# Two layer normalisations and a ball projection fused into one block, and a final pairwise sum moved from GpSimd to accumulating transfers, in a four-stage transformer kernel

## The chip, the cores and the metric

The kernel runs on one core of a Trainium2 chip. The metric is the device time of one execution in microseconds. Three runs of the kernel before gave a median of 1933.87 us (1932.71 to 1935.06). TensorE is called PE here, VectorE DVE, ScalarE ACT, GpSimd POOL and SyncE SP; SP issues nearly all transfers.

## The reference

An activation x of 2048 rows by 256 columns, float32, goes through four sublayers, each followed by `x = layernorm(x + f(x))` without gain or bias and with epsilon 1e-5:

1. causal attention with rotary embedding, 16 heads of width 128;
2. the ball projection, cut to what matters:

```python
out = einsum('bln,nk->blk', x, weight) * scale          # weight 256x256, scale 256
v_norm = maximum(norm(out, axis=-1, keepdims=True), 1e-7)
out = out * (tanh(v_norm) / (v_norm + 1e-7))
o_norm = maximum(norm(out, axis=-1, keepdims=True), 1e-7)
out = out * minimum(0.99 / o_norm, 1.0)
```

3. sliding-window attention (window 64), 16 query heads on 4 key/value heads;
4. a mixture of 16 experts (top 4 per row, at most 128 rows per expert, inner width 176), plus a shared expert of inner width 352. Each row's expert outputs, weighted, are summed and added to the shared output.

## The kernel before

The activation lives on the chip as `Y`: 16 tiles of 128 rows by 256 columns, float32. A float32 product is made of three products of halves (high by high, high by low, low by high), so each stage needs the transposed activation as `xT_hi` and `xT_lo`. Each stage is a block in which all five engines run their own instruction lists and meet only through semaphores; between two blocks all engines meet. PSUM has eight banks: `S` four, `TP` three, `PV` one.

The stretch that the change touches first lies between the two attentions and consists of three blocks:

- `norm_stage` "norm0" (lines 163 to 228). The 16 tiles go in four groups of four. DVE takes the statistics of all four groups (per group four `bn_stats` L163, four `bn_aggr` L166, one add of epsilon L169), ACT takes each group's root (L209), and DVE then inverts it (L174) and normalises the four tiles (L177). PE transposes a pair of tiles into one bank of `TP` (four transposes, L228), ACT copies the bank to `xT_hi` (L202), and DVE subtracts to get `xT_lo` (L183). Three banks are in use in turn.
- `ball_projection` (lines 882 to 974). PE makes the product of each pair of tiles (12 matmuls, L928) in a bank of `TP`; DVE multiplies it by the scale into `ball_out` in SBUF (L949); ACT squares and sums each tile (L938). Only when all 16 tiles are summed do root and tanh follow for all rows at once (L940, L942), on DVE the nine short steps to the factor (L953 to L970), and at last 16 operations `Y = out * factor + Y` (L973).
- `norm_stage` "norm1": the same as norm0. During it SP loads the first weights of the window attention (L1087 to L1092), and POOL splits them into halves (L1099, L1101).

Block by block, `meanwhile` is the call that lets a stage hand its first loads (`loads`) and splits (`splits`) to the block ahead of it.

The second place is the end of the expert stage. The outputs of the even experts are added row by row into the DRAM tensor `routed[0]`, those of the odd ones into `routed[1]`, by one indirect accumulating transfer per expert, which POOL issues (L1559); an expert's transfer waits for the one before it on the same tensor. When both tensors are complete, SP reads them back in four groups of tiles each, 512 KB a transfer, into `y_even` and `y_odd` (L1541); POOL adds the two (L1580), two tiles an operation; DVE adds the sum to `Y` (L1862), takes the statistics (L1865 to L1870), ACT the root (L1727), DVE inverse and offset (L1872, L1874), ACT normalises (L1730), and SP stores the group (L1544). Ahead of that DVE has added the shared expert's output to each tile (L1752) as PE delivers it (L1600).

## Time and profile before

| quantity | value |
|---|---|
| median of three runs | 1933.87 us |
| profiled execution, its own time | 1933.23 us |
| its span, first to last instruction | 1931.2 us |
| mean granted TensorE clock over the span | 0.967 |
| PE busy | 1785.3 us, 92% of the span |
| DVE busy | 1530.3 us, 79% |
| ACT busy | 1313.7 us, 68% |
| POOL busy | 1241.9 us, 64% |

The busy times are sums over the whole program. The first attention ends at about 1294 us, norm0, ball projection and norm1 fill the time up to about 1360 us, the window attention follows until about 1743 us, and the expert stage ends the kernel. A granted clock of 1.00 is the upper level of TensorE's clock (2.4 GHz), one of 0.50 the lower (1.2 GHz).

### The profile page before, as it was taken

What the parts mean: (1) busy time and instruction counts of PE and PEld (TensorE: products, weight loads), DVE (VectorE), ACT (ScalarE), POOL (GpSimd) and SP (SyncE); (2) the same over time, 40 slices, a digit from 0 to 9 for tenths busy, and PEclk for the clock granted to TensorE, in tenths of its full rate; (3) what the DMA queues carried; (4) which work ended last, traced back from release to release, by engine and by line L of the source; (5) the groups of instructions that cost most, each with busy time, mean ns of one, the idle gap of its engine ahead of it and who ended that gap; (6) DMA issues with size and microseconds to landing.
All of it is one profiled execution on the core that took longest, in us unless ns stands there. A gap on an engine that the chain in (4) does not pass through costs nothing. (4 is left out here: it accounts for less than half of the span.)

```text
span 1931.2 us, 35849 instructions
## 1 busy us (share of the span) xinstructions
PE 1785.3 (92%) x11920; PEld 1581.0 (82%) x11920; DVE 1530.3 (79%) x3293; ACT 1313.7 (68%) x2671; POOL 1241.9 (64%) x916
## 2 busy tenths in 40 slices
PE   5999999999999999999999999964899999997884
PEld 4888888988888889898888888854799989986453
DVE  4888889889888898898898988977566667665845
ACT  3778788788888887888888878853455545552122
POOL 3888888888888898888988988841132323210153
PEclk8999999999999999999999999986899999997997
DMA  3778788797787877977978778650111110107165
GB/s 106 138 143 165 139 157 149 150 161 133 149 157 141 161 142 151 163 138 144 166 144 159 142 144 166 130 99 31 50 30 52 38 33 21 23 11 247 30 135 145
DMA packets 625912, 230.80 MB, mean 120 GB/s; under 512 B 577128, under 2 KB 597832, under 8 KB 625736
## 3 DMA queue, kind: packets, MB, share of 16 engines
q1 hardware_dynamic: 622664, 224.41, 58.2%
q0 software_dynamic: 3072, 4.20, 1.3%
q8 instruction: 92, 1.51, 0.3%
q14 instruction: 84, 0.69, 0.1%
HBM read 33.75 MB, written 10.49 MB: 23 GB/s over the span
## 5 line engine op out<-in xcount | busy, mean ns | idle before, releaser
L543 POOL TENSOR_TENSOR l_halves<-l_probs,l_halves 128x1024 f16<-128x1024 f32 (+7 forms) x384 | 601.5, 1581 | 63.9 <-ACT l_halves L719 62.9
L818 DVE TENSOR_REDUCE l_pT_lo<-l_turned 128x1024 fp32r<-128x1024 f16 (+1 forms) x320 | 351.3, 1106 | 45.5 <-DMA l_turned<-l_halves 29.6
L643 PE MATMUL PV<-l_pT_hi,l_v_hi 128*128 128x256 f32 (+1 forms) x1152 | 325.7, 283 | 7.5 <-ACT l_pT_hi L731 4.9
L719 ACT ACTIVATE l_halves<-l_probs 128x1024 f16<-128x1024 f32 (+7 forms) x384 | 307.8, 806 | 31.3 <-DMA l_turned<-l_halves 27.4
L644 PE MATMUL PV<-l_pT_lo,l_v_hi 128*128 128x256 f32 (+1 forms) x1152 | 326.5, 283 | 0.0
L645 PE MATMUL PV<-l_pT_hi,l_v_lo 128*128 128x256 f32 (+1 forms) x1152 | 325.6, 283 | 0.0
L731 ACT ACTIVATE l_pT_hi<-l_turned 128x1024 fp32r<-128x1024 f16 (+1 forms) x320 | 302.6, 966 | 11.6 <-PE PV L645 10.6
L710 ACT ACTIVATE l_probs<-S,l_neg_max 128x1024 f32<-128x1024 f32 (+6 forms) x256 | 229.7, 897 | 31.6 <-DVE l_neg_max L805 26.4
L799 DVE TENSOR_REDUCE l_part_max<-S 128x1 f32<-128x1024 f32 (+6 forms) x256 | 241.3, 948 | 3.5 <-PE S L627 3.1
L1156 POOL TENSOR_TENSOR l_probs<-l_probs,l_row_inv 128x512 f32<-128x512 f32 x64 | 66.6, 1041 | 275.6 <-DVE l_row_inv L1364 275.6
L643 PEld LDWEIGHTS PV<-l_pT_hi,l_v_hi 128*128 128x128 f32 x1152 | 221.5, 192 | 12.7 <-ACT l_pT_hi L731 5.9
L644 PEld LDWEIGHTS PV<-l_pT_lo,l_v_hi 128*128 128x128 f32 x1152 | 221.6, 192 | 3.3
L645 PEld LDWEIGHTS PV<-l_pT_hi,l_v_lo 128*128 128x128 f32 x1152 | 221.4, 192 | 0.0
L527 POOL TENSOR_TENSOR l_direct<-l_direct,l_swapped 128x512 f32<-128x512 f32 x128 | 165.0, 1293 | 86.0 <-DMA l_swapped<-l_crossed 85.5
L623 PE MATMUL S<-l_qk_hi 128*128 128x512 f32 (+3 forms) x448 | 177.9, 397 | 3.0 <-POOL l_qk_lo L532 2.0
L532 POOL TENSOR_TENSOR l_qk_lo<-l_direct,l_qk_hi 128x512 fp32r<-128x512 f32 x128 | 164.7, 1293 | 17.0 <-ACT l_qk_hi L696 17.0
L625 PE MATMUL S<-l_qk_hi,l_qk_lo 128*128 128x512 f32 (+3 forms) x448 | 164.9, 368 | 0.0
L624 PE MATMUL S<-l_qk_lo,l_qk_hi 128*128 128x512 f32 (+3 forms) x448 | 163.2, 364 | 0.0
L1326 ACT ACTIVATE l_probs<-l_masked,l_neg_max 128x128 f32<-128x128 f32 x256 | 99.9, 391 | 76.9 <-DVE l_neg_max L1375 76.9
L597 PE MATMUL TP<-xT_hi,l_w_both 128*128 128x512 f32 x384 | 138.4, 409 | 5.6 <-issue 3.0
L799 DVE TENSOR_REDUCE l_part_max<-TP 128x1 f32<-128x1024 f32 (+3 forms) x128 | 104.5, 816 | 28.7 <-PE TP L625 27.7
L710 ACT ACTIVATE l_probs<-TP,l_neg_max 128x1024 f32<-128x1024 f32 (+3 forms) x128 | 101.7, 795 | 31.0 <-DVE l_neg_max L807 11.2
(277 smaller groups left out, 4990.5 us busy)
## 6 DMA issues: line engine op xcount, KB each, us to landing
l_swapped<-l_crossed SPq DMA_DIRECT2D x256, 128.0 KB, 2.6
l_swapped<-in_wqkv SPq DMA_DIRECT2D x16, 384.0 KB, 3.0
l_turned<-l_halves SPq DMA_TRANSPOSE x384, 4.2
moe_wgu<-in_w_gu SPq DMA_DIRECT2D x16, 352.0 KB
routed<-moe_zeros SPq DMA_DIRECT2D x8, 512.0 KB, 7.5
l_late_hi<-l_v_hi SPq DMA_DIRECT2D x28, 128.0 KB, 2.3
l_late_lo<-l_v_lo SPq DMA_DIRECT2D x28, 128.0 KB, 2.4
moe_wdown<-in_w_down SPq DMA_DIRECT2D x16, 176.0 KB
```

The lines of the kernel that those rows point to most:

```text
L527: pool.tensor_tensor(direct[:, n % 2, :], direct[:, n % 2, :], swapped[:, n % 2, :], ALU.add).then_inc(rotated, 1)
L543: pool.tensor_tensor(halves[:, n % HALVES, 0:m, 1, :], probs[:, n % 3, 0:m * P].rearrange("p (n c) -> p n c", c=P), halves[:, n % HALVES, ...
L623: pe.matmul(to, qk_hi[:, 0, q], qk_hi[:, 1, keys], start=True, stop=False)
L625: last = pe.matmul(to, qk_lo[:, 0, q], qk_hi[:, 1, keys], start=False, stop=not final)
L643: pe.matmul(PV[:, cols], v_hi[:, k, :], hi, start=(k == 0), stop=False)
L644: pe.matmul(PV[:, cols], v_hi[:, k, :], lo, start=False, stop=False)
L645: last = pe.matmul(PV[:, cols], v_lo[:, k, :], hi, start=False, stop=(k == 2 * j + 1))
L710: act.activation(probs[:, n % 3, 0:piece_blocks(i, p) * P], scores_of(i, p), ACT.Exp, bias=neg_max[:, i:i + 1], accum_out=part_sum[:, i, p ...
L719: act.activation(halves[:, n % HALVES, 0:m, 0, :], probs[:, n % 3, 0:m * P].rearrange("p (n c) -> p n c", c=P), ACT.Copy).then_inc(halved_ ...
L731: act.activation(pT_hi[:, CHUNKS.index((j, g)) % 2, 0:m, :], turned[:, SHARES.index((j, g // 2)) % 3, start:start + m, 0, :, :].rearrange( ...
L799: dve.tensor_reduce(part_max[:, i, p:p + 1], scores_of(i, p), AX.X, ALU.max, negate=True).then_inc(part_max_done, 1)
L818: dve.tensor_reduce(pT_lo[:, CHUNKS.index((j, g)) % 2, 0:m, :], turned[:, SHARES.index((j, g // 2)) % 3, start:start + m, 1, :, :].rearran ...
```

## The change

The three blocks between the attentions become one, `ball_stage`, which the window attention calls as its `meanwhile`. In it:

- the scale is multiplied into the weight on POOL before the weight is split, so `ball_out` and its 8 scalings are gone; the product of pair g stays in a PSUM bank of its own (`S` 0 to 3, `PV`, `TP` 0 to 2), and the squares (ACT) and the final `Y = product * factor + Y` (DVE) read it there;
- the normalising of tiles moves from DVE (L177) to ACT (`Identity` with scale and bias, as at L1730), for which DVE computes an offset per group after the inverse;
- groups of tiles follow each other through all steps in an order written out per engine; the length of the rows, tanh and factor are computed in two halves of eight tiles;
- the loads and splits of the window attention's first weights follow at once behind those of the ball projection, in the same block;
- the second normalisation transposes into the four banks of `S`.

At the end of the kernel the even sums are read as before into one buffer `y`, from the time when `routed[0]` is complete; then POOL, when `routed[1]` is complete and a group of `y` has landed, issues a transfer that adds `routed[1]`'s group onto `y` in SBUF. DVE adds `y` to `Y` by `scalar_tensor_tensor` (times 1.0, plus) instead of `tensor_tensor`. Some semaphores of the end are now shared with the earlier normalisations.

```diff
-        meanwhile(loads=loads, splits=splits)
-        block = ctx.enter_context(nc.Block())
+            pool.tensor_tensor(w_raw[:, :, :], w_raw[:, :, :], scale_all[:, :].unsqueeze(1).to_broadcast([P, KT, D]), ALU.mult).then_inc(w_scaled, 1)
...
+            splits(pool)
...
+            turn(0, 0)
+            turn(0, 1)
+            turn(0, 2)
+            turn(0, 3)
+            project(0)
+            project(1)
+            turn(0, 4)
+            turn(0, 5)
+            project(2)
+            turn(0, 6)
+            turn(0, 7)
+            for g in range(3, PAIRS):
+                project(g)
+            for g in range(PAIRS):
+                turn(1, g)
...
+            for c in range(GROUPS):                       # ACT
+                root(0, c)
+                if c >= 1:
+                    normalise(0, c - 1)
+                if c >= 2:
+                    high(0, 2 * (c - 2))
+                    high(0, 2 * (c - 2) + 1)
+            normalise(0, 3)
+            for g in range(4, PAIRS):
+                high(0, g)
+            for half in range(2):
+                for t in range(8 * half, 8 * half + 8):
+                    square(t)
+                length(half)
+            for c in range(GROUPS):
+                root(1, c)
+                normalise(1, c)
+                if c >= 1:
+                    high(1, 2 * (c - 1))
+                    high(1, 2 * (c - 1) + 1)
+            high(1, PAIRS - 2)
+            high(1, PAIRS - 1)
...
+            for c in range(GROUPS):                       # DVE
+                variance(0, c)
+                if c >= 1:
+                    inverse(0, c - 1)
+                if c >= 2:
+                    low(0, 2 * (c - 2))
+                    low(0, 2 * (c - 2) + 1)
+            inverse(0, 3)
+            for g in range(4, PAIRS):
+                low(0, g)
+            into_ball(0)
+            add(range(8))
+            variance(1, 0)
+            variance(1, 1)
+            into_ball(1)
+            add(range(8, 12))
+            inverse(1, 0)
+            add(range(12, 16))
+            inverse(1, 1)
+            variance(1, 2)
+            low(1, 0)
+            low(1, 1)
+            variance(1, 3)
+            inverse(1, 2)
+            low(1, 2)
+            low(1, 3)
+            inverse(1, 3)
+            for g in range(4, PAIRS):
+                low(1, g)
...
-            for n in range(2):
-                sp.wait_ge(added[n], 16 * E // 2)
+            sp.wait_ge(added[0], 16 * E // 2)
             for c in range(GROUPS):
-                for of, y in zip(routed, (y_even, y_odd)):
-                    sp.dma_start(y[:, PER * c:PER * (c + 1), :], rows(of)[:, PER * c:PER * (c + 1), :]).then_inc(y_in[c], 16)
+                group = slice(PER * c, PER * (c + 1))
+                sp.dma_start(y[:, group, :], rows(routed[0])[:, group, :]).then_inc(y_in[c], 16)
...
+            pool.wait_ge(added[1], 16 * E // 2)
             for c in range(GROUPS):
-                pool.wait_ge(y_in[c], 32)
-                for t in range(PER * c, PER * (c + 1), 2):
-                    pool.tensor_tensor(y_even[:, t:t + 2, :], y_even[:, t:t + 2, :], y_odd[:, t:t + 2, :], ALU.add).then_inc(paired, 1)
+                group = slice(PER * c, PER * (c + 1))
+                pool.wait_ge(y_in[c], 16)
+                pool.dma_start(y[:, group, :], rows(routed[1])[:, group, :], accum_op=ALU.add).then_inc(paired[c], 16)
...
+                dve.wait_ge(paired[c], 16)
                 for t in range(PER * c, PER * (c + 1)):
-                    dve.wait_ge(paired, t // 2 + 1)
                     dve.wait_ge(s_added, t + 1)
-                    dve.tensor_tensor(Y[:, t, :], Y[:, t, :], y_even[:, t, :], ALU.add).then_inc(summed, 1)
+                    dve.scalar_tensor_tensor(out=Y[:, t, :], in0=Y[:, t, :], scalar=1.0, in1=y[:, t, :],
+                                             op0=ALU.mult, op1=ALU.add).then_inc(summed, 1)
```

In this list `turn` is the transposing of a pair, `project` the 12 matmuls of a pair, `high` and `low` the making of `xT_hi` and `xT_lo`, `square` the squares of one tile, `length` root and tanh of a half, `into_ball` the nine short steps, `add` the final operation per tile, `variance`, `root`, `inverse` and `normalise` the steps of the normalisation per group; the first argument is 0 for the normalisation ahead of the ball projection and 1 for the one behind it. A `turn(0, g)` from g = 3 on waits for `low` of the pair that held the bank. The two comments naming an engine are added here.

## Rows read from the trace of the kernel before

**Rows 1.** Page, busy tenths of the span in 40 equal slices

```profile
PE   5999999999999999999999999964899999997884
```

**Rows 2.** Windows: length, each engine's busy time (instructions), granted clock, DMA share, GB/s

```profile
1293.00:1313.20 20.20, 6.92 (x32) 5.12 (x32) 18.87 (x66) 6.88 (x13) 2.40 (x3) 0.66 0.07 20
1313.20:1338.00 24.80, 13.16 (x96) 12.99 (x96) 13.69 (x33) 9.00 (x35) 0.00 (x0) 0.78 0.00 1
1338.00:1359.90 21.90, 8.28 (x33) 6.07 (x33) 20.22 (x64) 6.88 (x13) 6.96 (x8) 0.50 0.19 66
1905.10:1931.20 26.10, 0.00 (x0) 0.00 (x0) 19.24 (x61) 9.12 (x20) 8.19 (x6) 0.54 0.46 151
```

**Rows 3.** Timeline of DVE, 1286 to 1372: start, length, operation, idle before it

```profile
1294.00 1.41 DVE L163 BATCH_NORM_STATS2 norm_stats<-Y 128x6 f32<-128x256 f32 x4 [0.32 <-PEq L372]
...
1295.79 1.40 DVE L163 BATCH_NORM_STATS2 norm_stats<-Y 128x6 f32<-128x256 f32 x4
...
1326.70 0.69 DVE L949 TENSOR_TENSOR ball_out<-TP,ball_scale_all 128x512 f32<-128x512 f32 x1 [0.74 <-PE TP L928]
...
1330.21 0.18 DVE L960 TENSOR_TENSOR ball_factor<-ball_tanh,ball_inv 128x16 f32<-128x16 f32 x1 [0.93 <-ACT ball_tanh L942]
...
1331.55 6.42 DVE L973 SCALAR_TENSOR_TENSOR Y<-ball_out,ball_factor,Y 128x256 f32<-128x256 f32 x16
...
1343.71 1.57 DVE L169 TENSOR_SCALAR norm_var_eps<-norm_moments 128x4 f32<-128x4 f32 x1
...
1358.70 0.69 DVE L183 TENSOR_TENSOR xT_lo<-TP,xT_hi 128x512 fp32r<-128x512 f32 x1 [0.61 <-ACT xT_hi L202]
```

**Rows 4.** Timeline of ACT, 1286 to 1372

```profile
1303.61 0.60 ACT L202 ACTIVATE xT_hi<-TP 128x512 fp32r<-128x512 f32 x1 [1.88 <-PE TP L228]
...
1317.24 0.42 ACT L938 ACTIVATE ball_squares<-ball_out 128x256 f32<-128x256 f32 x1 [4.78 <-DVE ball_out L949]
...
1317.65 0.40 ACT L938 ACTIVATE ball_squares<-ball_out 128x256 f32<-128x256 f32 x1
...
1328.59 1.28 ACT L942 ACT_TABLE_LOAD   x1
```

**Rows 5.** Timeline of PE, 1286 to 1372

```profile
1354.25 1.09 PE L228 MATMUL TP<-ident,Y 128*128 128x128 f32 x4 [0.22 <-DVE xT_lo L183]
...
1359.86 0.55 PE L1192 MATMUL TP<-l_wkv_hi,xT_hi 128*128 128x256 f32 x1 [1.83 <-PEq L101]
```

**Rows 6.** Windows around the projection's matmuls, columns as in rows 2

```profile
1313.00:1315.00 2.00, 1.50 (x7) 1.53 (x8) 0.18 (x1) 0.00 (x0) 0.00 (x0) 0.50 0.00 0
...
1320.00:1326.00 6.00, 6.00 (x52) 6.00 (x51) 2.96 (x5) 3.66 (x17) 0.00 (x0) 1.00 0.00 0
```

**Rows 7.** Timeline of DVE, 1840 to 1932

```profile
1905.09 3.55 DVE L1862 TENSOR_TENSOR Y<-Y,moe_y_even 128x256 f32<-128x256 f32 x4
...
1918.03 1.43 DVE L1862 TENSOR_TENSOR Y<-Y,moe_y_even 128x256 f32<-128x256 f32 x4
...
1925.54 0.16 DVE L1874 SCALAR_TENSOR_TENSOR moe_offset<-moe_moments,moe_rstd 128x4 f32<-128x4 f32 x1
```

**Rows 8.** Timeline of ACT, 1840 to 1932

```profile
1925.73 2.07 ACT L1730 ACTIVATE Y<-Y,moe_offset,moe_rstd 128x256 f32<-128x256 f32 x4 [0.44 <-DVE moe_offset L1874]
```

**Rows 9.** Timeline of POOL, 1840 to 1932

```profile
1892.81 1.55 POOL L1559 DMA_INDIRECT routed<-moe_e_out,moe_token  x1 [1.17 <-DMA routed<-moe_e_out,moe_token]
```

**Rows 10.** DMA, 1876 to 1897: queue, packets, MB, share of 16 engines; issues, us to landing

```profile
q0 software_dynamic: 1153, 1.05, 44.7%
...
moe_y_even<-routed SPq DMA_DIRECT2D x1, 512.0 KB, 3.9
routed<-moe_e_out,moe_token POOLq DMA_INDIRECT x8, 3.8
```

**Rows 11.** DMA, 1889 to 1897, GB/s in 40 slices of 0.2 us

```profile
GB/s 0 0 0 0 0 0 36 77 97 113 184 113 31 5 0 0 82 108 102 184 144 36 0 0 0 0 0 0 0 41 72 102 123 149 123 41 5 0 0 41
```

**Rows 12.** DMA, 1896 to 1916, columns as in rows 10

```profile
q1 hardware_dynamic: 4477, 4.45, 68.3%
```

More of the change, by code:

```diff
@@ L879, in _, with ball_stage @@
                 turn(h, aheads_of(h))
-def ball_projection(nc, core, weight, scale, xT_hi, xT_lo, meanwhile):
-    Y, TP = core.Y, core.TP
+def ball_stage(nc, core, weight, scale, xT_hi, xT_lo, loads, splits):
+    Y, TP, S, PV, ident = core.Y, core.TP, core.S, core.PV, core.ident
+    GROUPS, PER = 4, TILES // 4
+    STEPS = 9
     with ExitStack() as ctx:
@@ new lines, in normalise, with high @@
+            def normalise(nth, c):
+                act.wait_ge(offset_done, at(nth, GROUPS, c + 1))
+                for t in range(PER * c, PER * (c + 1)):
+                    act.activation(Y[:, t, :], Y[:, t, :], ACT.Identity, bias=offset[:, t:t + 1], scale=rstd[:, t:t + 1]).then_inc(tile_ready, 1)
+            def high(nth, g):
+                act.wait_ge(turned, at(1 + nth, PAIRS, g + 1))
+                cols = slice(2 * P * g, 2 * P * (g + 1))
+                act.activation(xT_hi[:, :, cols], turned_of(nth, g).rearrange("p (k c) -> p k c", k=KT), ACT.Copy).then_inc(hi_done, 1)
@@ L971, in _, with variance @@
-            dve.wait_ge(step, 9)
-            for t in range(TILES):
-                dve.scalar_tensor_tensor(out=Y[:, t, :], in0=out[:, t, :], scalar=factor[:, t:t + 1], in1=Y[:, t, :],
-                                         op0=ALU.mult, op1=ALU.add)
+            def variance(nth, c):
+                tiles, group = range(PER * c, PER * (c + 1)), slice(PER * c, PER * (c + 1))
+                if nth == 1:
+                    dve.wait_ge(added, PER * (c + 1))
+                for t in tiles:
+                    dve.bn_stats(stats[:, t, :], Y[:, t, :]).then_inc(statistics, 1)
+                for n, t in enumerate(tiles):
+                    dve.wait_ge(statistics, at(nth, 2 * TILES, 2 * PER * c + n + 1))
+                    dve.bn_aggr(moments[:, t, :], stats[:, t, :]).then_inc(statistics, 1)
+                dve.wait_ge(statistics, at(nth, 2 * TILES, 2 * PER * (c + 1)))
+                dve.tensor_scalar(var_eps[:, group], moments[:, group, 1], LN_EPS, None, ALU.add).then_inc(variance_done, 1)
@@ new lines, in add @@
+            def add(tiles):
+                for t in tiles:
+                    dve.scalar_tensor_tensor(out=Y[:, t, :], in0=product_of(t // 2)[:, t % 2 * D:(t % 2 + 1) * D], scalar=factor[:, t:t + 1],
+                                             in1=Y[:, t, :], op0=ALU.mult, op1=ALU.add).then_inc(added, 1)
+            for c in range(GROUPS):
[5 more added lines that the diff above has]
+                    low(0, 2 * (c - 2) + 1)
```

162 lines of the change are left out of this document (106 added, 56 removed).

## The prediction

> **What bounds the kernel now.** I read the page's slices first: PE is busy nine tenths nearly everywhere except in the slices 27 and 28 and the last ones [rows 1]. The change touches just these two places and nothing of the attentions, so the question is how long the two are. The windows give the first: three blocks, 20.2, 24.8 and 21.9 us; in the first and third DVE is busy 18.9 and 20.2 us and PE 6.9 and 8.3, so DVE sets their pace; in the middle one nobody is full, DVE 13.7, PE 13.2, ACT 9.0 [rows 2]. From the first statistics at 1294.00 to the window attention's first matmul at 1359.86 it is 65.9 us [rows 3, 5]. In the tail, from 1905.1 to 1931.2, PE does nothing, DVE 19.2 us [rows 2]; its chain of groups ends with the offset at 1925.54 + 0.16 = 1925.7, and ACT's last four tiles and the last store follow [rows 7, 8].
>
> **The new block, walked.** Prices per group of four tiles: statistics 1295.79 - 1294.00 = 1.8 on DVE [rows 3]; inverse and offset 0.3 (two short operations, 0.16 each as in [rows 7]); normalising on ACT 2.07 as in the tail [rows 8], 2.0 until the next can start; root 0.2, taken as short as these. A copy to `xT_hi` is 0.60 [rows 4], two in 1.1; a `low` 0.69 [rows 3]; a transposed pair 1.09 at the lower clock level, some 0.7 at the upper [rows 5]; a square 1317.65 - 1317.24 = 0.41 [rows 4]; an add 6.42/16 = 0.40 [rows 3]; a table load 1.28 [rows 4]; the 12 matmuls of a pair 12 x 6.0/52 = 1.4 at the upper level, and some 2.6 at the lower, by 7 in 1.5 [rows 6]. The engines' written orders then give this path:
>
> - DVE statistics of groups 0 and 1, inverse 0: 1294.0 to 1297.9. ACT normalise 0, root, normalise 1, copies 0 and 1 (5.3): 1303.3. In this order DVE sits idle from about 1300 on, since `low` of pair 0 stands ahead of the statistics of group 3.
> - DVE `low`, statistics 3, inverse 2 (2.9): 1306.3. ACT normalise 2, two copies (3.1): 1309.4. DVE `low`, inverse 3 (1.0): 1310.5. ACT normalise 3, copy (2.6): 1313.1. DVE `low` 0.7 and PE's last transposes 1.0: 1314.8. PE's products 3 to 7, five times 1.4: 1322.0.
> - Squares 0 to 7 don't wait for that: ACT runs them from 1315.5, done 1318.8; root, table load, tanh (1.7): 1320.5. Six short steps on DVE, 1331.55 - 1330.21 = 1.34 [rows 3]: 1321.9. Eight adds 3.2: 1325.1. Under them ACT squares tiles 8 to 15 and pays one of the two added table loads.
> - Statistics of two groups 3.6, nine short steps 2.0, four adds 1.6, inverse 0.3: 1332.6.
> - ACT normalise 0, root, DVE inverse 1, ACT normalise 1, two copies (5.7): 1338.3. DVE `low`, statistics 3, inverse 2 (2.8): 1341.2. ACT normalise 2 and copies 3.1, DVE 1.0: 1345.4. ACT normalise 3 and four copies 4.2, last `low` 0.7: 1350.4.
>
> The next block's first matmul came 1359.86 - 1359.39 = 0.47 after the last `low` [rows 3, 5]: 1350.9, against 1359.86, a gain of 9.0. Where it comes from: 8 scalings of 0.69 with their waits [rows 3], 16 adds that now run beside the second half's squares, two meetings of all engines, and transposes and products under the normalising. What it pays: 32 tiles at 0.5 on ACT instead of on DVE, two table loads, and the idle stretches of both engines that an order in turns makes. Two deductions. The splits of the window's weights now run at about 1301 to 1308, beside the first normalisation. Before, such splits held an epsilon add for 1.57 [rows 3], where such a short operation takes some 0.17; now mostly statistics 3 stands in their way, for which I take 0.5. And some 25 handoffs at a few hundredths each, 0.5. POOL's scaling of the weight (about 1.3 more) ends near 1301, before the first product at 1304.8, and is free; were that cover gone, it would cost its 1.3. The first part: **-8.0 us**. Bounds: -9.5 with no deduction and a better fit, -4.5 with the second rival below.
>
> **The tail.** The last even expert's transfer lands at about 1893.9: POOL issued it at 1892.81 - 1.17 - 1.55 = 1890.1, and it lands after 3.8 [rows 9, 10]. SP now reads the even groups from there instead of at 1896.7, first landing 3.9 later, 1897.8 [rows 10]. The odd tensor is complete at 1892.81 + 3.8 = 1896.6. So POOL issues the first accumulating transfer at 1897.9. Two prices are not in the trace. Its issue: the indirect one of 128 rows takes 1.55 [rows 9], four times that for 512 rows is 6.2; the lower end 1.0 or so; I take 1.6, since no index is read per row. Its movement: the indirect one of 128 KB takes 0.447 x 21 / 8 = 1.17 us of all 16 engines [rows 10], 4.7 for 512 KB; as plain reads go, 4.45 MB in 0.683 x 20 us, 1.6 [rows 12]. The slices show the indirect transfers run up to 149 and 184 GB/s in their middle and slow at both ends [rows 11], and 512 KB at 160 is 3.3. I take 4.0, nearer to the same operation. Traffic starts 0.45 after the issue ends (1892.81 + 1.55 = 1894.36, slice 29 is 1894.8) [rows 9, 11]: 1899.9. The even reads left then take 1.4 of the engines. First sum complete: 1899.9 + 1.4 + 4.0 + 0.6 = 1905.9; the others every 4.0.
>
> The Trainium skill, DMA: Bandwidth & Descriptors, section Anatomy of one DMA, fits a POOL-issued transfer as 2.0 us and bytes at 436 GB/s. By that the 512 KB would take 1.2 us to move, the sums would all be there before DVE is free, and the tail would gain 4.4 instead of 3.7; the indirect ones of rows 10 do not move at that rate.
>
> DVE is free at 1905.1 (shared output, unchanged). A group takes now (1925.70 - 1918.03)/2 = 3.83 undisturbed, but the first two took 1918.03 - 1905.09 = 12.94, since four adds last 3.55 where they last 1.43 later [rows 7], while POOL adds too. With POOL's adds gone, 5.3 us of that go. `scalar_tensor_tensor` for the plain add costs 0.40 for 0.34 a tile, 0.2 a group: 4.03. Chain: 1905.9 + 4 x 4.03 = 1922.0 against 1925.7, **-3.7**; late next is DVE itself, and before it the first sum. I shade to -3.4 for an issue that is a little longer.
>
> The Trainium skill, SBUF — State Buffer, section Who interferes with whom, says that a DVE operation with two SBUF inputs and a GpSimd one that reads SBUF shut each other out, and that descriptor writing on GpSimd starves under DVE's two-port modes. The 3.55 [rows 7] agrees with the first; the second speaks against the change, as the issues run in DVE's busiest stretch, and no row shows it. It stands beside the last rival.
>
> Sum: -11.4. The profiled execution had 1931.2 of span and 2.0 around, 1933.23; the median shown is 0.6 above. 1933.9 - 11.4 = **1922.5**; its profile would show a span near 1919.8.
>
> **Rivals.**
> 1. Accumulating at the indirect rate, 4.7 a group: last sum at 1899.9 + 1.4 + 18.8 + 0.6 = 1920.7, chain end 1924.7, tail -1.0; 1924.9. For it: the same operation [rows 10]. Against: its middle slices [rows 11].
> 2. The first part is worth less: the clock stays at its lower level (1.2 GHz, as the transposes of rows 5 and the windows of rows 6 show it) in the products, 2.6 for 1.4, last product 1328. Then the second half's squares end 4 later, and its root, load and tanh are no longer covered: about +2.2; with stalls by the splits as before, +1.3 more; part one -4.5; 1926.0. For it: the granted clock is 0.50 at 1313 before the products [rows 6]; against: it rises within them.
> 3. POOL's issue binds, 6.2 a group: last sum 1897.9 + 24.8 + 4.9 = 1927.6, end 1931.6, tail +5.9; the whole still gains 2.1: 1931.8.
> 4. Slower. The issue costs 6.2 and is shut out while DVE makes its four two-input adds, 1.7: 7.9 a group. Last sum 1897.9 + 31.6 + 4.9 = 1934.4, end 1938.4, tail +12.7; 1938.6. The point from which it decides: a group's sum every 6.7 us eats the whole 8.0 (last sum at 1929.7).
> 5. Everything fits, the sums arrive before 1905.1: -9.5 and -4.4; 1920.0.
>
> **Chances.** Forecast 0.50, rival 1 0.16, rival 2 0.15, rival 3 0.06, rival 4 0.06, rival 5 0.07. The range 1919.0 to 1929.5 holds the first three and the fifth and combinations of 1 and 2. A measurement here can tell 0.2%, 3.9 us, from no change. Faster by more takes the forecast and rivals 1, 2 and 5: 0.87; within it, rival 3: 0.07; slower: 0.06.
>
> **What would show it.** One block from 1294.0 with the next matmul at 1351 to 1352; `ball_out` gone; five table loads instead of three up to the window attention's first; DVE waits of 2 to 3 us for ACT's `xT_hi` in it, and ACT waits for DVE's offsets. In the tail: DVE's four adds in 1.7 in every group, groups 4.0 apart, the accumulating transfers' issue near 1.6 and their sums 4 apart; final offset at about 1914, with all earlier shifted by 8. The forecast is wrong if DVE waits for transfers in every group of the tail (rivals 1, 3, 4) or the new block lasts over 60 us.

## The result, and the profile after

The changed kernel takes 1912.74 us (median of four runs, 1912.29 to 1918.04) against 1933.29 for the kernel before on the same chip (four runs, 1931.68 to 1935.06): a ratio of 0.991, 95% interval 0.9894 to 0.9926. It is faster, as forecast, but the forecast was 1922.5 and the range 1919.0 to 1929.5, so the time lies 6 us below the range. The profiled execution took 1912.97 us, its span is 1911.1.

The page's busy tenths of the changed kernel answer to [rows 1]: slices 27 to 29, 6, 4 and 8 before, are 8, 5 and 7 now, hardly fuller.

```profile
span 1911.1 us, 35831 instructions
...
PE   5999999999999999999999999985799999997984
```

Windows of the changed kernel (columns as in [rows 2]): three parts of the one block, cut ahead of ACT's first squares and ahead of its first tile of the second normalisation, and the tail.

```profile
1291.08:1315.30 24.22, 13.95 (x70) 12.38 (x71) 16.08 (x51) 13.85 (x29) 10.56 (x12) 0.65 0.23 76
1315.30:1332.30 17.00, 6.97 (x60) 6.76 (x58) 12.64 (x51) 12.71 (x42) 0.00 (x0) 0.85 0.00 1
1332.30:1351.10 18.80, 8.39 (x32) 5.74 (x33) 11.14 (x37) 12.43 (x27) 0.00 (x0) 0.50 0.00 0
1889.30:1905.80 16.50, 0.00 (x0) 0.00 (x0) 13.89 (x60) 7.16 (x17) 0.00 (x0) 0.64 0.81 172
```

Where DVE was full in both normalisations (18.9 of 20.2 us, 20.2 of 21.9), now no engine is: in the last part DVE is busy 11.1 and ACT 12.4 of 18.8 us. They work in turns. The timeline of DVE in the block shows how:

```profile
1291.08 1.41 DVE L1047 BATCH_NORM_STATS2 ball_stats<-Y 128x6 f32<-128x256 f32 x4 [0.32 <-PEq L372]
...
1296.66 0.69 DVE L1052 TENSOR_SCALAR ball_var_eps<-ball_moments 128x4 f32<-128x4 f32 x1
...
1297.47 1.00 DVE L1059 SCALAR_TENSOR_TENSOR ball_offset<-ball_moments,ball_rstd 128x4 f32<-128x4 f32 x1
1301.09 1.29 DVE L1065 TENSOR_TENSOR xT_lo<-TP,xT_hi 128x512 fp32r<-128x512 f32 x2 [2.62 <-ACT xT_hi L1001]
...
1304.00 0.54 DVE L1052 TENSOR_SCALAR ball_var_eps<-ball_moments 128x4 f32<-128x4 f32 x1
...
1304.66 2.32 DVE L1059 SCALAR_TENSOR_TENSOR ball_offset<-ball_moments,ball_rstd 128x4 f32<-128x4 f32 x1
...
1321.93 3.23 DVE L1097 SCALAR_TENSOR_TENSOR Y<-S,ball_factor,Y 128x256 f32<-128x256 f32 x8
...
1347.87 2.48 DVE L1065 TENSOR_TENSOR xT_lo<-S,xT_hi 128x512 fp32r<-128x512 f32 x4 [2.62 <-ACT xT_hi L1001]
```

`xT_lo` waits 2.62 us for ACT, five times in the block; four tiny operations take 0.69, 1.00, 0.54 and 2.32 us where the same ones later take 0.17. POOL's and ACT's timelines beside the longest:

```profile
1304.60 2.37 POOL L1255 TENSOR_TENSOR l_wq_lo<-l_wq_raw,l_wq_hi 128x1024 fp32r<-128x1024 f32 x1
```

```profile
1307.02 2.08 ACT L996 ACTIVATE Y<-Y,ball_offset,ball_rstd 128x256 f32<-128x256 f32 x4 [2.23 <-DVE ball_offset L1059]
```

DVE's 2.32 us end with POOL's 2.37 us, and ACT stood still until then. The next block's first matmul came at 1351.12 (PE's timeline), so the block lasted 1351.12 - 1291.08 = 60.0 us, against 65.9 [rows 3, 5]:

```profile
1351.12 0.55 PE L1346 MATMUL TP<-l_wkv_hi,xT_hi 128*128 128x256 f32 x1 [2.59 <-PEq L887]
```

The tail, by the timelines of DVE, POOL and ACT and the transfers' rates from 1876 to 1896 (40 slices of 0.5 us):

```profile
1890.41 1.43 DVE L2018 SCALAR_TENSOR_TENSOR Y<-Y,moe_y 128x256 f32<-128x256 f32 x4 [1.11 <-DMA moe_y<-routed]
...
1894.20 1.43 DVE L2018 SCALAR_TENSOR_TENSOR Y<-Y,moe_y 128x256 f32<-128x256 f32 x4
...
1905.49 0.16 DVE L2031 SCALAR_TENSOR_TENSOR moe_offset<-moe_moments,moe_rstd 128x4 f32<-128x4 f32 x1
```

```profile
1876.91 1.55 POOL L1714 DMA_INDIRECT routed<-moe_e_out,moe_token  x1 [1.14 <-DMA routed<-moe_e_out,moe_token]
1882.87 2.75 POOL L1736 DMA_DIRECT2D moe_y<-routed  x2 [4.41 <-DMA routed<-moe_e_out,moe_token]
```

```profile
GB/s 33 125 105 0 0 27 100 74 309 383 279 256 369 385 375 389 363 352 344 342 258 223 186 193 201 193 193 197 205 201 191 195 203 199 197 195 197 207 199 195
```

All groups have their four adds in 1.43 us (3.55 in the first before, [rows 7]) and are 3.79 us apart; DVE waits once, 1.11 us, for the first sum. The last shared add to the last offset took 16.36 us, 20.54 before. The plain reads run at up to 389 GB/s, the accumulating transfers at some 197.

Cut at the same events, the two profiled executions compare so (us; "attention 1" is everything up to the first statistics of the block; "rest" ends with the last shared add):

```
                attention1  block  window  norm2  logits  to onehot   rest   tail   end
before            1294.00   65.86  383.84  15.45   12.47      18.77  114.77  20.54  5.50
changed           1291.08   60.04  380.48  14.97   10.15      17.80  114.77  16.36  5.45
difference          -2.92   -5.82   -3.36  -0.48   -2.32      -0.97    0.00  -4.18 -0.05
```

"Window" is the window attention, from its first matmul to the first statistics behind it; "norm2" ends with the first matmul of the logits (the experts' scores of each row), "logits" with the next product's first, "to onehot" with DVE's first `moe_onehot`. The two places that the change touches gave 10.0 us, not far from the 11.4 forecast. The other 10 us come from stages whose code is the same. That is what most experiments are about.

### The profile page after: what moved, and what is told of

Its sections match the earlier page's. It is cut to its first block and busy times, and to the rows that moved or that the text cites. A ratio compares the mean times of both kernels' runs of the same rounds, so it can differ in the third digit from the quotient of the medians.

```text
span 1911.1 us, 35831 instructions
## 1 busy us (share of the span) xinstructions
PE 1779.7 (93%) x11920; PEld 1576.0 (82%) x11920; DVE 1512.8 (79%) x3270; ACT 1329.6 (70%) x2707; POOL 1238.0 (65%) x913
## 5 line engine op out<-in xcount | busy, mean ns | idle before, releaser
L731 ACT ACTIVATE l_pT_hi<-l_turned 128x1024 fp32r<-128x1024 f16 (+1 forms) x320 | 302.6, 966 | 10.2 <-PE PV L645 9.1
L643 PEld LDWEIGHTS PV<-l_pT_hi,l_v_hi 128*128 128x128 f32 x1152 | 220.8, 192 | 12.7 <-ACT l_pT_hi L731 5.8
```

Of the source, the lines that this page charges most:

```text
L643: pe.matmul(PV[:, cols], v_hi[:, k, :], hi, start=(k == 0), stop=False)
L731: act.activation(pT_hi[:, CHUNKS.index((j, g)) % 2, 0:m, :], turned[:, SHARES.index((j, g // 2)) % 3, start:start + m, 0, :, :].rearrange( ...
```

## The experiments

Each job timed the kernel before beside its runs; its medians were 1930.1, 1930.8, 1931.2, 1931.5 and 1928.7 us. "Profile" figures are stages cut as above.

**1. Which half of the change brings what.** The kernel before once more; the kernel before with the changed end of the expert stage; the changed kernel with the old end; the changed kernel.

> The kernel before, unchanged, a second profile of it. Theory A (the 10 us beyond the two changed places are a difference between executions and chips, such as the drift in the first attention): ratio 1.000, but the first attention's end (1294.0 in the first profile) and the window attention's length (383.8) move by 3 us either way between profiles. Theory B (they are caused by the change): both come back within 1 us, and the low-clock stretch at the start of the expert stage (about 1743 to 1777) comes back as well.

> The kernel before with the new expert stage only (even sums read early, odd sums added by transfers). Theory B: -4.2 us, the tail's own difference between the two profiles (20.5 to 16.4 us from DVE free to the last offset), and nothing in the first attention. Theory A: the same -4.2. A rival to both: SBUF places or the order of instructions in the program matter, then this also shortens the attentions, -7 or more.

> The kernel before with the new block only, the end of the kernel as before. Theory A: -5.8 us, the block's own difference between the two profiles (65.9 to 60.0 us). Theory B: -15 to -16, since the window attention (-3.4), the first matmuls of the expert stage (-3.3) and the first attention (-2.9) come with it; the low-clock stretch of the expert stage is then short as in the changed kernel.

> The changed kernel, unchanged, a second profile and a ratio on the same chip as the others. Theory A: ratio about 0.995 (-10 us). Theory B: ratio 0.9895 (-20 us) again, with the logits' matmuls of the expert stage at about 10.3 us against 12.6.

```
                ratio (95% interval)      attention1  block  window  logits  tail
c1_before       1.0005 (0.9991, 1.0019)     1290.33   66.03  383.81   12.43  19.73
c2_tail_only    0.9981 (0.9968, 0.9995)     1295.15   65.65  383.87   12.57  16.55
c3_ball_only    0.9948 (0.9931, 0.9964)     1291.77   60.03  381.25    9.63  20.09
c4_after        0.9913 (0.9894, 0.9932)     1294.90   59.40  381.14    9.69  17.00
```

Attention 1 is 1290 to 1295 us long in kernels of either kind: its 2.9 us were the difference of two executions, as theory A has it. But the window attention is 2.6 us shorter, and the logits 2.8, just where the new block is, as theory B has it. So each theory was right for one part, and the times fit neither: the new block alone gives 10 us (7 to 13), where A expected 5.8 and B 15 to 16, and the whole change 17 (13 to 20), where A expected 10 and B 20. The tail alone gives 3.7 (1.0 to 6.2) for an expected 4.2.

**2. The window attention.** The waits of DVE in the window attention, in the kernel before run again (engine, what it waited for: us in total, times, longest):

```profile
DVE l_pT_lo L1395 <- issue: 2.6, 1, 2.6
...
DVE l_row_max L1371 <- issue: 1.1, 1, 1.1
```

"issue" means that DVE waited for nothing the profile shows. Both stand just behind the one jump back to the loop's start (`dve.Fori(1, HKV - 1)` runs its body twice); the changed kernel has neither. The change leaves the loop's body alone but makes DVE's program ahead of it 31 instructions shorter.

```diff
 # d1_pad_after: changed kernel, ahead of the first xT_lo (two of these waits are built into one instruction)
+for n in range(61):
+    dve.wait_ge(statistics, 16 + n % 2)      # 31 instructions
 # d2_pad_before: kernel before, head of the ball projection
+for n in range(66):
+    dve.wait_ge(scale_in, 16)                # 33 instructions
```

> The changed kernel with 31 more instructions on DVE that only wait for a semaphore value long reached, put where DVE waits 2.6 us for the first xT_hi of the block, so that they cost the block nothing. They move the start of the window attention's loop in DVE's program from instruction 2852 back to 2883, where the kernel before has it. Theory P (place): the 2.7 and 1.1 us that DVE stood idle with nothing to wait for, just behind the jump back to the loop's start in the window attention, depend on where the loop lies in DVE's program. It expects both waits back and the window attention at 383.8 us instead of 380.5 to 381.2. Theory Q (timing): they depend on what else ran then, on semaphores or on ACT's order. It expects no such wait, and 381 us.

> The kernel before with 33 such waiting instructions on DVE at the head of the ball projection (some 1.5 us, mostly under DVE's wait for the first product). The loop starts at instruction 2916 instead of 2883. Theory P with a pattern that repeats every 64 instructions (2916 = 2852 + 64) expects the two idle waits gone and the window attention at 381 us, with the rest of the kernel before unchanged, so 1 to 3 us less in all. Theory P with another pattern expects the waits unchanged or of another size. Theory Q expects 383.8 us and a time 0 to 1.5 us longer.

```profile
DVE l_pT_lo L1552 <- issue: 2.9, 1, 2.9
DVE l_row_inv L1521 <- issue: 1.5, 1, 1.5
```

With the 31 instructions (waits above) both waits are back and the window attention takes 386.4 us (ratio of the whole 0.9936, 0.9919 to 0.9954), even more than before: from 1540 to 1560, around the waits, the granted clock was 0.91 there as well. With the 33 in the kernel before there is no such wait, and it takes 381.0 (ratio 0.9988, 0.9975 to 1.0002, so the whole is not shown to be faster). The place of the loop in DVE's program decides. Over all runs, by the start of the loop in DVE's program as built: loop start at instruction 2852, 2853, 2854 or 2916 no wait, at 2876 waits of 2.6 and 1.1 us, at 2868 one of 2.7, at 2883 both. What happens in the wait is seen in the DMA view of c1_before, 1547 to 1552, in which DVE stood still from 1547.0 to 1549.65 and from 1550.8 to 1551.9 (packets, MB, share):

```profile
DMA  0000020000000000000000000200000000000000
...
q14 instruction: 2, 0.02, 1.2%
```

Two packets on an instruction queue, at 1547.7 and 1550.2, and none in the kernel with the 33 instructions around its jump. By their place they bring DVE's program. The Trainium skill, Runtime: NRT & Kernel Launch, section Instruction fetch mechanics, says the same: a taken branch whose target is not in the two blocks of 256 instructions that the engine holds stalls for a fetch of the target's block. The traces agree that a fetch stands behind the jump, with 2.6 to 2.9 us for the first and 1.1 to 1.5 for the next. Why the starts 2852 to 2854 and 2916 are spared and 2868 to 2883 are not stays open.

**3. The logits.** The matmuls of the logits ran in 12.59 us (64) in c1_before, in 10.31 in the changed kernel. The windows of the two, from the end of the window attention on, show why (first c1_before):

```profile
1748.17:1754.17 6.00, 5.74 (x30) 5.77 (x31) 5.17 (x18) 3.36 (x6) 0.00 (x0) 0.55 1.00 290
1754.17:1756.17 2.00, 0.95 (x10) 0.75 (x8) 0.49 (x3) 1.70 (x5) 0.00 (x0) 1.00 1.04 305
1756.17:1760.17 4.00, 4.00 (x24) 4.00 (x25) 1.02 (x3) 1.07 (x1) 0.00 (x0) 0.61 1.06 328
```

```profile
1739.60:1745.60 6.00, 5.69 (x32) 5.23 (x32) 5.21 (x18) 3.80 (x7) 0.00 (x0) 0.67 1.02 302
1745.60:1747.60 2.00, 1.06 (x11) 1.06 (x10) 1.03 (x4) 1.70 (x4) 0.00 (x0) 1.00 1.04 311
1747.60:1751.60 4.00, 4.00 (x34) 4.00 (x33) 0.49 (x2) 0.53 (x1) 0.00 (x0) 0.85 1.02 333
```

In the same four microseconds, 16 to 20 us behind the window attention's end, the granted clock is 0.61 in one and 0.85 in the other: 24 matmuls against 34. The clock falls to the lower level (1.2 GHz) after the window attention, rises during the transposes and falls once more during the logits. Where its first fall comes 1.5 to 2.6 us after the window attention's end, the logits take 9.6 to 10.4 us; where it comes 2.9 to 3.6 after it, 12.2 to 12.6. This holds in all twenty profiles of this study, eleven of the first kind and nine of the second, whatever the kernel (the kernel before with 33 more instructions 9.7, the changed kernel with late splits 12.5). What decides where it falls I tested by a delay of the changed kernel, theory C against chance.

```diff
 # f3_delay_short: head of DVE's block; f4_delay_long has a second one of 1152 columns
+dve.tensor_scalar(xT_hi[:, 0, :], Y[:, 0:8, :].rearrange("p t d -> p (t d)"), 0.0, None, ALU.add)
 # g1_end_delay_short: end of DVE's block; g2_end_delay_long has a second one of 1600
+dve.tensor_scalar(scratch[:, :], flat_y, 0.0, None, ALU.add)
```

> The changed kernel with one more DVE instruction at the head of its block, a copy of 2048 columns into a region that is not yet in use, some 2.2 us, before anything else there can begin: a pure delay. Theory C: norm2, logits and onehot took 42.9 to 43.2 us in all profiles of kernels whose block and window attention had the changed kernel's lengths, and 46.6 to 46.8 in those with the lengths of the kernel before, because the TensorE clock, which falls and rises at times not tied to the stage, falls 1.5 to 2.6 us after the window attention's end in the first and 2.9 to 3.2 us after it in the others. A delay of 2.2 us moves the end past this: 46.7 for 43, and the kernel is 2.2 + 3.7 = 5 to 6 us slower than the changed one (in the times some 1920 against 1915). Rival (chance alone): 2.2 us slower, 43 or 46.7 at random.

> The same with a second copy of 1152 columns ahead of it, some 3.4 us of delay in all. Theory C expects that the clock's fall is again at the early place, 43 us for norm2 to onehot, and that this kernel, though delayed by 1.2 us more, is 2 to 2.5 us faster than the one with the shorter delay. Rival (chance alone): 1.2 us slower than that one.

> The changed kernel with one DVE instruction more at the very end of its block, behind the last xT_lo: a copy of 4096 columns into a buffer that nothing reads, 2.4 us (twice the 1.23 us that 2048 columns took). Nothing can hide it, the next block begins that much later. Theory C: the TensorE clock's fall then comes 2.9 to 3.7 us after the window attention's end instead of 1.5 to 2.6, norm2 to onehot take 45 to 46.8 us instead of 43, and the kernel is 5 to 6 us slower than the changed one, a time of some 1920. Rival (chance alone): 2.4 us slower, 1917 to 1918, and the fall anywhere.

> The same with a second copy, of 1600 columns, behind the first: a delay of some 3.4 us. Theory C: the clock's fall is again 1.5 to 2.6 us after the window attention's end, norm2 to onehot take 43 us, and the kernel is 3.4 us slower than the changed one and 2 to 2.5 us faster than the one with the shorter delay. Rival (chance alone): 1 us slower than that one.

```
                    ratio (95% interval)      block   clock's fall behind window end   logits
f3_delay_short      0.9929 (0.9903, 0.9955)   58.65            1.5                      10.4
f4_delay_long       0.9941 (0.9922, 0.9960)   58.15            1.5                      10.3
g1_end_delay_short  0.9944 (0.9927, 0.9962)   62.52            1.9                      10.0
g2_end_delay_long   0.9933 (0.9916, 0.9949)   62.49            3.0                      12.5
```

f3 and f4 told nothing apart: the copy took 1.23 us, not 2.2, and the block, counted here from the statistics behind the copies, gave as much back. g1's copy (2.28 us) should have brought the long logits and brought the short ones; g2's second copy (0.98) was swallowed by a block that was 0.9 us shorter ahead of the copies (56.2 against 57.1 up to its last row of `xT_lo`), so the two have blocks of one length, and the clock's fall came at 1.9 us in one and at 3.0 in the other. Theory C fell: equal lengths give both kinds, and the four ratios do not tell the kernels apart. That the logits' length follows the clock's fall is shown. In both profiles of the changed kernel the fall came early, in both of the kernel before late, and the stretch of upper clock that ends with it shows a link to the waits of experiment 2 (us; the rise is counted from the window attention's first matmul):

```
profiles                                          rise         upper clock for  logits
no idle wait, 10                                  3.0 to 5.0   378.9            9.6 to 10.4
no idle wait, 4 (d4, e1, f2, g2)                  5.7 to 6.1   378.9            12.4 to 12.5
idle wait, 5 (before, c1, c2, d3, e2)             3.5 to 4.7   382.3            12.2 to 12.6
```

With the rise at the same place, the kernels with the wait had the late fall and the long logits, those without it the early fall and the short ones: the upper clock lasted 3.4 us longer, the stage 2.8 at most. Where the clock rises differs between executions, and a rise after 5.7 us gave the long logits without the wait too. So the change, by taking the wait away, seems to make the short logits likelier. This is read from the profiles and no run was made for it; the twentieth, d1, has the waits and short logits, but its clock also fell for 3.4 us in the middle of the window attention, just behind them.

**4. The block.** Two edits of the changed kernel: DVE normalises the tiles again; the splits of the window attention's weights wait.

```diff
 # d3_norm_on_dve, in inverse(nth, c); ACT's normalise is empty
-dve.scalar_tensor_tensor(out=offset[:, group], ...)
+for t in range(PER * c, PER * (c + 1)):
+    dve.tensor_scalar(Y[:, t, :], Y[:, t, :], moments[:, t, 0:1], rstd[:, t:t + 1], ALU.subtract, ALU.mult).then_inc(tile_ready, 1)
 # d4_late_splits
+pool.wait_ge(offset_done, GROUPS)
 splits(pool)
```

> The changed kernel, but in its one block DVE normalises the 32 tiles again (subtract mean, times inverse), as the kernel before did, and makes no offsets; everything else of the block stays. My reading, that in both normalisations DVE was the full engine and that part of the gain comes from giving 32 x 0.4 us of it to ACT: block 60.0 + some 4 to 6 = 64 to 66 us. Rival, that the gain comes from the fusion alone and that the handoffs between ACT and DVE cost as much as they save: block 58 to 61 us.

> The changed kernel, but POOL begins to split the window attention's weights only when the fourth group's offset is made (about 1307 in the changed kernel's profile), so that they run beside PE's products, where DVE has little to do, instead of 1296 to 1307. Theory S: the four stretched short DVE operations there (0.69, 1.00, 0.54 and 2.32 us instead of 0.17) and the stretched statistics are POOL's doing, and cost the block the some 3 us by which it missed what I forecast for it. Expected: those operations at 0.2, block 57 us, 2.5 to 3 us less in all. Rival R: they are stretched by something else, or the time is lost again when the splits run beside DVE's last xT_lo and its short steps: block 59.5 to 60.5 us.

```
                 ratio (95% interval)      block
d3_norm_on_dve   0.9934 (0.9913, 0.9955)   55.5     (its loop starts at 2876: 3.7 us of idle waits)
d4_late_splits   0.9924 (0.9909, 0.9938)   58.1
```

Late splits, DVE's timeline: the offset that took 2.32 us takes 0.16.

```profile
1301.27 1.19 DVE L1053 TENSOR_SCALAR ball_var_eps<-ball_moments 128x4 f32<-128x4 f32 x1
...
1302.58 0.99 DVE L1060 SCALAR_TENSOR_TENSOR ball_offset<-ball_moments,ball_rstd 128x4 f32<-128x4 f32 x1
...
1309.40 0.16 DVE L1060 SCALAR_TENSOR_TENSOR ball_offset<-ball_moments,ball_rstd 128x4 f32<-128x4 f32 x1
```

The excess over 0.17 of the stretched operations fell from 3.9 us to 1.9, and the block by 1.8 from the changed kernel's mean of 59.9 in six profiles. What is left stands beside the scaling and the splits of the ball weight itself, which must come early. Theory S holds, at two thirds of the size expected. The time of the whole does not show the 1.8 us (0.9924 against 0.9913 in another job); in its profile the logits are long.

My other reading fell: with the normalising back on DVE the block is 4.4 us shorter, not 4 to 6 longer (the kernel as a whole is not faster, with its idle waits and long logits), and that although POOL now stretches DVE's wide operations (d3's DVE timeline):

```profile
1299.99 1.38 DVE L1058 TENSOR_SCALAR Y<-Y,ball_moments,ball_rstd 128x256 f32<-128x256 f32 x4
...
1303.76 3.25 DVE L1058 TENSOR_SCALAR Y<-Y,ball_moments,ball_rstd 128x256 f32<-128x256 f32 x4
...
1310.20 3.44 DVE L1058 TENSOR_SCALAR Y<-Y,ball_moments,ball_rstd 128x256 f32<-128x256 f32 x4
...
1340.93 1.28 DVE L1064 TENSOR_TENSOR xT_lo<-S,xT_hi 128x512 fp32r<-128x512 f32 x2
```

A group takes DVE 1.38 us and ACT 2.07, and the last row has no wait where the changed kernel has 0.82 and 2.62: DVE goes on with the next group's statistics while PE and ACT turn this one. The Trainium skill, SBUF — State Buffer, section Who interferes with whom, says that a DVE operation in a two-port mode, which `tensor_scalar` can enter, and a GpSimd operation shut each other out for a whole instruction. The traces agree: 3.25 and 3.44 beside POOL, 1.38 without.

**5. Together.** First both edits with 40 waiting instructions ahead of the short steps; then each group's tiles shared, two by DVE and two by ACT (late splits, no waiting instructions).

```diff
 # e2_mixed_late: DVE normalises tiles 4c and 4c+1, ACT the other two
+for t in range(PER * c, PER * c + 2):
+    dve.tensor_scalar(...).then_inc(tile_ready, 2)
-for t in range(PER * c, PER * (c + 1)):      # ACT
+for t in range(PER * c + 2, PER * (c + 1)):
+    act.activation(...).then_inc(act_ready, 1)
```

> The changed kernel with three edits in its block: DVE normalises the tiles (as in the run before this one that gave 55.5 us), POOL splits the window attention's weights only when the sixteenth tile is normalised, and 40 waiting instructions on DVE ahead of the nine short steps, where it idles 2.5 us, put the window attention's loop at instruction 2916. Theory S (POOL's splits stretch DVE's operations with two SBUF inputs or wide SBUF ones): the two groups of four normalised tiles that took 3.25 and 3.44 us take 1.4, so the block is 55.5 - 3.9 - some 0.5 = 51 to 52 us. Theory P with the pattern of 64: no idle DVE wait behind the loop's jump, window attention 381. In all some 1908 to 1912 us. Rival: the splits' cost comes back beside the projection, or the 40 instructions outlast DVE's idle time, block 53.5 to 56.

> As the kernel with late splits, but in each group DVE normalises the first two tiles and ACT the last two, at the same time; no waiting instructions, so the window attention's loop starts at instruction 2868. If DVE is what the second half of the block waits for (it is busy without a gap there when it normalises alone), the half of the work that it hands over is worth 0.69 - 0.17 for the offset, 0.5 us, per group, and the block takes 49 to 51 us. Rival: the handoffs to ACT and back (2.6 us of DVE waiting for xT_hi in each group of the changed kernel) return, and the block is 52 to 56 us. For the loop's place 2868 nothing is forecast: the idle waits behind the jump are there or not.

```
                 ratio (95% interval)      block  window  logits
e1_dve_late_pad  0.9902 (0.9882, 0.9921)   53.95  381.56  12.45
e2_mixed_late    0.9918 (0.9893, 0.9943)   53.40  382.14  12.19
```

Both blocks missed their forecasts by at least 2 us; e1 as a whole took 1911.3 us, within its 1908 to 1912. In e1 the 40 instructions took 3.1 us (0.08 each) and outlasted DVE's idle time by 0.8; the ball weight's splits held one group of tiles for 3.23 us. In e2 the handoffs came back at 0.99 us each, not at 2.6.

**6. The tail.** The first accumulating transfer in two halves; the even sums read only when both tensors are complete.

```diff
 # e3_tail_split
+for some in ((slice(0, 2), slice(2, 4)) if c == 0 else (group,)):
+    pool.dma_start(y[:, some, :], rows(routed[1])[:, some, :], accum_op=ALU.add)...
 # e4_tail_late_read
-sp.wait_ge(added[0], 16 * E // 2)
+for n in range(2):
+    sp.wait_ge(added[n], 16 * E // 2)
```

> The changed kernel, but the first accumulating transfer of the end is issued as two of two tiles each, 256 KB, so that the first sum lands sooner. In the changed kernel DVE waits 1.1 to 1.8 us for that first sum, and for no later one. If this wait costs the tail what it shows and a half moves in half of the 2.7 us, the tail is 0.6 to 1.2 us shorter. Rival: an issue of two tiles costs POOL as much as one of four (2.75 us for the first), and the second half comes as late as before or later: tail unchanged or up to 1 us longer.

> The changed kernel, but SP reads the even sums only when both tensors are complete, as the kernel before did. It parts the tail's gain of some 4 us into the early read and the adds that left POOL. My theory: the odd tensor is complete about 2.8 us before POOL's first accumulating issue can only just start now, and a read takes 3.9 us to land, so the first sum comes 3 to 4 us later, DVE waits 4 to 5.5 us for it instead of 1.1 to 1.8, and the tail takes 19.5 to 20.5 us as before: the early read is worth all of the gain, the adds' leaving only makes room for it. Rival: the read was never on the path, tail 16.5 to 17 us.

DVE's timeline of e3 and of e4:

```profile
1891.57 0.75 DVE L2021 SCALAR_TENSOR_TENSOR Y<-Y,moe_y 128x256 f32<-128x256 f32 x2
1893.44 0.76 DVE L2021 SCALAR_TENSOR_TENSOR Y<-Y,moe_y 128x256 f32<-128x256 f32 x2 [1.12 <-DMA moe_y<-routed]
```

```profile
1899.28 1.43 DVE L2019 SCALAR_TENSOR_TENSOR Y<-Y,moe_y 128x256 f32<-128x256 f32 x4 [3.24 <-DMA moe_y<-routed]
```

e3 (0.9912, 0.9891 to 0.9933) begins the adds 1.9 us sooner than the second half allows, which by its own lines is worth the 0.7 of two adds. Its tail is 16.4 us all the same: the twelve profiles with the undivided transfer and the early read have 15.7 to 17.1, 16.4 in the mean, so the forecast 0.6 to 1.2 us were not seen. e4 (0.9937, 0.9913 to 0.9961): DVE waits 3.24 us, not 4 to 5.5, and the tail is 18.5 us. So the early read is worth 18.5 - 16.4 = 2.1 of the gain, and not all of it, as my theory had it. The rest was not tried by itself, but DVE's timeline of the kernel before accounts for it:

```profile
1910.26 0.71 DVE L1870 TENSOR_SCALAR moe_var_eps<-moe_moments 128x4 f32<-128x4 f32 x1
...
1911.46 0.73 DVE L1874 SCALAR_TENSOR_TENSOR moe_offset<-moe_moments,moe_rstd 128x4 f32<-128x4 f32 x1
1912.11 3.56 DVE L1862 TENSOR_TENSOR Y<-Y,moe_y_even 128x256 f32<-128x256 f32 x4
```

Beside POOL's adds these and the first group's 3.55 lasted 5.4 us longer than the same operations later (1.43, 0.17 and 0.16). Without that excess and with DVE's wait for the first sum, 20.5 - 5.4 + 1.1 = 16.2 and 20.5 - 5.4 + 3.2 = 18.3, which is the changed kernel's tail and e4's to 0.2 us.

**7. A faster version.** Shared tiles, late splits, the halved transfer, and waiting instructions where DVE idles anyway, in the kernel's first block (48 for f1; 40 for f2, whose tiles are all DVE's).

```diff
+if source is not None:
+    for n in range(2 * 48):
+        dve.wait_ge(core.ident_in, 16)
```

> The kernel with late splits and tiles shared by DVE and ACT (block 53.4 us), with the first accumulating transfer in two halves, and with 48 waiting instructions on DVE in the kernel's first block, where DVE idles until 7.2 us, so that the window attention's loop starts at instruction 2916. Theory P: no idle DVE wait behind the loop's jump, window attention 380 to 381 us. The 0.7 us of the halved transfer add to it. Block and window together then last some 434 us, 1.6 less than in that kernel's profile; by theory C (the logits are short, as in the changed kernel, when the clock's fall comes early after the window attention's end, which goes with the lengths of the stages before it) the stages from norm2 to onehot take 43 us or 46.7, and by the lengths 43 is likelier. Expected in all 1907 to 1910 us, against 1931 for the kernel before. Rival: the place of the loop gains its 2 us and the logits stay at 46.7: 1911 to 1913.

> The same with all tiles normalised by DVE: late splits, halved first transfer, 40 waiting instructions in the kernel's first block instead of ahead of the nine short steps, where they outlasted DVE's idle time by 0.8 us. Expected: block 53.95 - 0.8 = 53.1 us, window attention 381, in all 1907 to 1911 us. If POOL's splits, which now end 0.5 us behind the first short step, still stretch it (0.60 for 0.17 us), the block is 53.5.

f1 takes 1907.4 us (1906.5 to 1911.4), a ratio of 0.9879 (0.9859 to 0.9899); block 53.1, window attention 380.5 without an idle wait. Its median is the lowest of all kernels here; its interval overlaps that of the changed kernel's 0.9913 (0.9894 to 0.9932) in another job, so how much it wins over it is not settled to the microsecond. By the stages it is 53.1 against 59.9 in the block. f2: 1911.8 us, 0.9905 (0.9886 to 0.9925), block 53.8 for 53.1 to 53.5, long logits.

## Why the prediction missed

By its own steps:

- **The walk of the block: its order right, one term mis-sized.** Five waits for `xT_hi`, ACT waiting for offsets, five table loads before the window attention's, all as told. Moved by the 2.9 us that attention 1 ended earlier, the walk had the third group's offset at 1303.4, and it came at 1307.0; at the first adds the block was 2.9 us behind the walk (1321.9 against 1319.0) and at its end 3.1 (1351.1 against 1348.0). This is the deduction for the splits: 0.5 was taken, and 3.9 us of stretching, some 3 on the path, is what came. I had looked for what the splits would stretch and named the statistics; they stretched the offset, two SBUF inputs and 0.17 us long, that the change itself had added. With the 1.0 deducted, the block missed by 2.2 (-5.8 for -8.0). Experiment 4 shows this for the window's weights (2.5 of the 3.9; with these splits late the block is 1.8 shorter). The other 1.4 (from the 0.69 and 1.00 above) stand beside the ball weight's scaling and splits; the walk held the scaling to be free, because it ends before the first product, and did not ask what it stretches:

```profile
1296.07 1.27 POOL L934 TENSOR_TENSOR ball_w_raw<-ball_w_raw,ball_scale_all 128x512 f32<-128x512 f32 x1 [4.93 <-DMA ball_scale_all<-in_ball_scale]
1297.41 1.04 POOL L936 TENSOR_TENSOR ball_w_hi<-ball_w_raw,ball_zero 128x512 fp32r<-128x512 f32 x1
```

- **"32 tiles at 0.5 on ACT instead of on DVE".** The price was right (2.07 us a group), and I left it standing as part of a gain. What the change pays for it is larger than what it gets: with the tiles on DVE the same block is 4.4 us shorter (experiment 4). The prediction had no rival for a single edit that costs while the whole gains.
- **The tail: mechanism right, three sizes off.** Issue 1.4 for 1.6; movement 2.7 us a group for 4.0 (512 KB at 197 GB/s; the plain-read end of the bounds was 1.6, the indirect one 4.7); the adds 1.43 for 1.7 in a group. In these two profiles rival 5 came nearer than the forecast: -4.2 against its -4.4 and my -3.4. Over all profiles the tail went from 20.1 (four) to 16.4 (twelve), -3.7, near the forecast. That is partly luck: its sum rests on three sizes that were off.
- **"The change touches just these two places and nothing of the attentions".** This is the step that put the time outside the range. It holds for the code and not for the time. 2.7 us of the window attention were a fetch of instructions that depended on how many instructions stand ahead of the loop (experiment 2). The 2.9 of attention 1 are a difference between executions. By the means of the profiles, -6.0 (block) - 3.7 (tail) - 2.7 = -12.4 is what the runs attribute to the change. The timed ratios of the changed kernel ask for 14 to 20 us in one job and 13 to 20 in the other. The 3.7 us between the window attention's end and `moe_onehot` (46.7 to some 43.0), which come with the early fall of the clock, would make it 16.1, within both; the table of experiment 3 speaks for it, and how often each kind comes in either kernel was not measured.
- Rivals 1 to 4 did not occur: DVE waited once for a sum; POOL's issue never bound. Of rival 2's condition a part came: the first three products ran mostly at the lower level (0.41 us a matmul), the last five, which the path goes through, at the upper (12 matmuls in 1.4 us).

## What to carry to other kernels

Before giving an engine's work to another, ask who waits in the new order, not who is fuller: a handoff chain DVE, ACT, PE, ACT, DVE cost more in this block (2.6 us of DVE's waiting in five of its groups) than the 1.4 us of DVE's work that it saved. A small operation with two SBUF inputs beside POOL's long ones can be as long as POOL's (2.32 us beside 2.37): look for every instruction in POOL's stretch, the newly added ones too. And where a program has a loop on an engine, look for "issue" waits behind its jump in before; an edit ahead of the loop can move them, and some tens of waiting instructions in an idle stretch, 0.08 us each, can take them away (33 did here).

## What was not expected of the hardware

- Instructions of DVE that only wait for a value long reached took 0.08 us each (40 in 3.1 us).
- An accumulating transfer of 512 KB from DRAM into SBUF moved at 197 GB/s, where plain reads of the same rows ran at up to 389, and its issue took POOL 1.26 to 1.38 us for 512 rows, where an indirect one of 128 rows took 1.55.
- The first fetch behind a loop's jump held DVE for 2.6 to 2.9 us, the second for 1.1 to 1.5; loops that started at 2852 and at 2916, 64 apart, had neither.
- Two level changes of the TensorE clock a microsecond earlier or later against the stage made the same 64 matmuls 10.2 or 12.7 us long, in kernels that differ by one copy far ahead of them (g1, g2).
